# Second expert routing: rows gathered and added by an inverse slot list instead of being sent out and collected

**Profiler page.** How to read it: one execution, slowest core, us unless ns; L and a number is a source line. 1 busy time by engine, 2 the same in 40 slices (tenths; PEclk the granted TensorE clock), 3 DMA queues, 4 the chain that set the end, 5 groups by cost and what they waited for, 6 DMA issues and landing times. The chain is left out here.

```text
span 2831.2 us, 58601 instructions
## 1 busy us (share of the span) xinstructions
PE 2441.9 (86%) x18758; PEld 1902.9 (67%) x18758; DVE 1657.5 (59%) x5062; ACT 1309.8 (46%) x3319; POOL 636.0 (22%) x815
## 2 busy tenths in 40 slices
PE   5999999999999699699999999998102999999960
PEld 4777777777777599577777777775101888888850
DVE  3666666666665455366666666665632555555534
ACT  3555555555555355277777777775001333333310
POOL 0111111111121420233333333331044000000027
PEclk9999999999999799699999999998555999999985
DMA  5211100000000244100000000000011222222013
GB/s 144 88 58 48 64 15 19 15 19 15 19 15 9 69 133 134 32 17 21 20 19 20 20 20 20 20 20 17 29 48 60 82 87 88 83 76 75 30 45 109
DMA packets 109279, 135.72 MB, mean 48 GB/s; under 512 B 12541, under 2 KB 96549, under 8 KB 109093
## 3 DMA queue, kind: packets, MB, share of 16 engines
q1 hardware_dynamic: 96904, 114.86, 13.5%
q0 software_dynamic: 12288, 19.72, 2.5%
HBM read 96.82 MB, written 37.68 MB: 48 GB/s over the span
## 5 line engine op out<-in xcount | busy, mean ns | idle before, releaser
L1764 ACT ACTIVATE a_prob<-a_prob,a_low 100x361 f32<-100x361 f32 x512 | 301.0, 589 | 10.4 <-DVE a_low L2040 10.4
L2040 DVE CUSTOM_DVE_ANT_0 a_prob<-a_scores,a_mask 100x361 f32<-100x361 f32 x512 | 251.5, 528 | 92.4 <-PE a_scores L1928 74.1
L1944 PEld LDWEIGHTS a_pt<-ident,a_prob 100*121 100x121 f32 x1536 | 185.1, 186 | 139.3 <-issue 95.7
L1780 ACT ACTIVATE a_PT<-a_pt 121x600 f32<-121x600 f32 x256 | 171.9, 671 | 175.7 <-PE a_pt L1944 172.0
L1944 PE MATMUL a_pt<-ident,a_prob 100*121 100x100 f32 x1536 | 229.1, 285 | 1.6 <-ACT a_PT L1780 1.5
L1928 PE MATMUL a_scores<-a_KT,a_QT 32*100 32x361 f32 x1024 | 221.6, 510 | 5.5 <-POOL a_KT L1656 4.8
L422 ACT ACTIVATE a_prob<-a_prob,a_low 100x461 f32<-100x461 f32 x256 | 173.7, 679 | 94.9 <-DVE a_low L754 94.9
L754 DVE CUSTOM_DVE_ANT_0 a_prob<-a_scores,a_mask 100x461 f32<-100x461 f32 x256 | 153.3, 637 | 103.6 <-PE a_scores L605 96.0
L1410 DVE TENSOR_TENSOR e_sg<-e_sg,e_up 128x500 f32<-128x500 f32 x128 | 86.4, 675 | 215.7 <-ACT e_sg L1367 215.7
L1367 ACT ACTIVATE e_sg<-e_gate 128x500 f32<-128x500 f32 x128 | 75.3, 588 | 278.2 <-PE e_up L1321 263.3
L2457 POOL DMA_INDIRECT c_got<-eout,c_idx x64 | 67.5, 1055 | 596.2 <-DVE c_idx L2466 577.6
(11 more groups left out here) (310 smaller groups left out, 6778.0 us busy)
## 6 DMA issues: line engine op xcount, KB each, us to landing
a_ctx_in<-in_ctx SPq DMA_DIRECT2D x64, 256.0 KB, 2.7
e_rows<-disp SPq DMA_DIRECT2D x24, 500.0 KB
eout<-e_y SPq DMA_DIRECT2D x96, 125.0 KB
raw_up<-in_W SPq DMA_DIRECT2D x8, 1024.0 KB, 10.4
raw_down<-in_W SPq DMA_DIRECT2D x8, 1024.0 KB, 5.4
raw_up<-in_pre SPq DMA_DIRECT2D x8, 1024.0 KB, 10.4
raw_gate<-in_gate SPq DMA_DIRECT2D x8, 1024.0 KB, 12.6
raw_down<-in_post SPq DMA_DIRECT2D x8, 1024.0 KB, 14.8
```

What stands on the lines that cost most here:

```text
L1764: nc.scalar.activation(prob[:, k % 8, 0:SC], prob[:, k % 8, 0:SC], ACT.Exp, bias=low[:, k % 8:k % 8 + 1], scale=-1.0, accum_out=rsum[:, tu ...
L1780: nc.scalar.activation(PT[:, PT_SLOT[s], :, :], pt_ps[:KC1, :, 0:NC1 * S], ACT.Copy).then_inc(PT_ready, 1)
L1944: last = nc.tensor.transpose(pt_ps[:KC1, r, c * S:(c + 1) * S], prob[:, k % 8, c * KC1:(c + 1) * KC1], ident[:S, :S])
L2040: v.tensor_tensor_reduce(out=prob[:, k % 8, 0:SC], in0=scores_ps[SCORE_BANK[k]][:S, 0:SC], in1=mask[:, turn_of, :], scale=1.0, scalar=FLT_ ...
```

**Starting point.**

| what | value |
|---|---|
| time, median of 3 runs | 2833.99 us (2833.62 to 2838.41) |
| time of the profiled execution | 2832.99 us |
| span of its trace | 2831.2 us |
| PE busy | 2441.9 us (86%) |
| DVE busy | 1657.5 us (59%) |
| ACT busy | 1309.8 us (46%) |
| POOL busy | 636.0 us (22%) |
| DMA moved | 135.72 MB, 48 GB/s |

**Task.**

```python
h = x.reshape(-1, 256)                                   # 3200 tokens
probs = softmax(einsum('th,eh->te', h, router_weight))   # 8 experts
topk_probs, selected = top_k(probs, 2)
topk_probs = topk_probs / maximum(topk_probs.sum(-1), EPS)
capacity = 1000
# per expert: assignments in order of falling weight (ties by token); the first 1000 are kept
keep = slot < capacity
kept_w = where(keep, w, 0) / maximum(kept weight of the token, EPS)
expert_inputs[expert, slot] = h[token]                   # kept ones only
out_e = (einsum(in, pre) * silu(einsum(in, gate))) @ post
out = zeros.at[token].add(out_e[expert, slot] * kept_w)
x = x + out
```

**Change tried.**

`dispatch_1` and `combine_1` are gone. While it works, `attention_1` stores each batch's X rows to the output and its T rows to DRAM in token order (GpSimd's copy of T goes). At the start of `experts_1` the weights are turned to 128 partitions (16 for each expert, 200 tokens in each), the limit is found in 15 rounds of two bits with three trial values each, and running sums give each token a slot in each expert, kept ones first. For each expert, one-hot products on TensorE turn this into a list by slot of token numbers and shares: for the first expert ahead of its rows, for each later one during the first unit of the expert before it. GpSimd gathers each unit's rows by the list with four indirect DMAs and adds its results, scaled by the share as ScalarE empties PSUM, into the output in DRAM with four accumulating indirect DMAs. The adds of an expert wait for all those of the expert before. The zeroing of the slot rows during the first attention goes too.

```diff
 # attention_0, SyncE
-                with sp.Fori(0, 8) as k:
-                    load(k + 4)
-                    sp.dma_start(a["disp1"][bass.ds(k * (n1 // 8), n1 // 8)].rearrange("(p r) d -> p r d", p=NT),
-                                 res["zero"][:, None, :].broadcast_to([NT, n1 // 8 // NT, D])).then_inc(zeroed_late, 16)
+                with sp.Fori(4, 12) as b:
+                    load(b)
 # attention_1, SyncE
+                def store(b):
+                    sp.wait_ge(y_read, b + 1)
+                    sp.dma_start(dram_row(a["out"], b), row(X, b)).then_inc(x_stored, 16)
+                    sp.wait_ge(t_ready, b + 1)
+                    at = b * S
+                    dst = a["disp1"][at:at + S] if isinstance(b, int) else a["disp1"][bass.ds(at, S)]
+                    sp.dma_start(dst, t_row[:, :]).then_inc(t_stored, 16)
...
-                with sp.Fori(1, B) as b:
+                load(1)
+                load(2)
+                with sp.Fori(3, B) as b:
                     load(b)
+                    store(b - 3)
 # attention_1, VectorE: make_t
-                    wait(dve, t_kept, b)
+                    wait(dve, t_stored, 16 * b)
 # experts_1, GpSimd
+                def gather(u, k, q):
+                    wait_apart(pool, rT_done, DC * u, pool_tally)
+                    for t in range(TT):
+                        n = q * TT + t
+                        nc.gpsimd.indirect_dma_start(out=rows[:, t, :], out_offset=None, in_=tokens,
+                                                     in_offset=bass.IndirectOffsetOnAxis(ap=token_of[:, k, n:n + 1], axis=0)).then_inc(rows_in[t], 16)
+                def add_rows(u, k, q):
+                    for t in range(TT):
+                        n = q * TT + t
+                        wait_apart(pool, y_ready, TT * u + t + 1, pool_tally)
+                        nc.gpsimd.indirect_dma_start(out=out, out_offset=bass.IndirectOffsetOnAxis(ap=token_of[:, k, n:n + 1], axis=0),
+                                                     in_=y[:, t, :], in_offset=None, compute_op=ALU.add).then_inc(y_added[t], 16)
+                def body(i):
+                    for u, e, k, q, last, first_e, last_e in steps(i):
+                        if not last:
+                            if q == passes - 1:
+                                wait_apart(pool, found_read, 2 * (e + 2), pool_tally)
+                            gather(u + 1, (k + (q + 1) // passes) % 2, (q + 1) % passes)
+                        if q == 0 and not first_e:
+                            for t in range(TT):
+                                wait_apart(pool, y_added[t], 16 * u, pool_tally)
+                        add_rows(u, k, q)
 # experts_1, TensorE
+                def fold(e):
+                    pe.wait_ge(marks_ready, e + 1)
+                    for i in range(B // 4):
+                        pe.wait_ge(in_row_ready, B // 4 * e + i + 1)
+                        for j in range(4):
+                            last = mm(fold_ps[32 * j:32 * j + 32, :], marks[:, 4 * i + j, :], in_row[:S, 4 * i + j, :], start=(i == 0), stop=(i == B // 4 - 1))
+                    last.then_inc(fold_done, 1)
+                def find(e):
+                    pe.wait_ge(folded_ready, e + 1)
+                    mm(found_ps, folded[:, :], pick, start=True, stop=True).then_inc(found, 1)
 # TensorE's loop, per unit
-                        up(u, e, k)
+                        up(u, e, k, q == passes - 1 and not last_e)
                         if not last:
                             transposes(u + 1)
-                        down(u, k)
+                        if q == 0 and not last_e:
+                            pe.wait_ge(up_read, FT * (u + 1))
+                            fold(e + 1)
+                        for t in range(TT):
+                            if t == 2 and q == 0 and not last_e:
+                                find(e + 1)
+                            down(u, k, t)
 # experts_1, VectorE
+                def find_level():
+                    for n in range(BITS // 2):
+                        v.tensor_tensor(trial[:, :].bitcast(U32), bits[:, 3 * n:3 * n + 3], level[:, 0:1].bitcast(U32).broadcast_to([P, 3]), ALU.bitwise_or)
+                        v.drain()
+                        for i in range(3):
+                            last = v.tensor_scalar(reach[:, i, :], w_t[:, :], trial[:, i:i + 1], None, ALU.is_ge, ALU.add, accum_out=part[:, i:i + 1])
+                        last.then_inc(part_ready, 1)
+                        dve.wait_ge(count_done, n + 1)
+                        v.scalar_tensor_tensor(out=level[:, 1:4], in0=count_ps, scalar=CAP1 - 0.5, in1=trial[:, :], op0=ALU.is_ge, op1=ALU.mult)
+                        v.drain()
+                        v.tensor_reduce(level[:, 0:1], level[:, :], AX.X, ALU.max)
+                        v.drain()
+                def mark_rows(e, i):
+                    at = slice(4 * i, 4 * i + 4)
+                    v.tensor_tensor(in_row[:S, at, :], of_expert(row_at, e)[:, at, None].broadcast_to([S, 4, NT]),
+                                    table["slot_no"][:S, None, :].broadcast_to([S, 4, NT]), ALU.is_equal).then_inc(in_row_ready, 1)
 # VectorE's loop, per unit and f (of 8), behind the split of the hidden rows
+                            if q == 0 and not last_e:
+                                mark_rows(e + 1, f)
...
+                choose()
+                find_level()
+                give_slots()
+                dve.wait_ge(cleared, 2)
+                share_out()
+                mark(0)
+                for f in range(FT):
+                    mark_rows(0, f)
                 weights_low(0, 0, 0)
+                keep_found(0, 0)
...
 # experts_1, ScalarE, emptying y
-                            wait(act, y_stored[t % 2], 16 * (TT // 2 * u + t // 2))
+                            wait(act, y_added[t], 16 * u)
...
+                            nc.scalar.activation(y[:, t, :], y_ps[t % 2][:NT, 0:D], ACT.Copy, scale=share_of[:, k, n:n + 1]).then_inc(y_ready, 1)
```

More of the change, by code:

```diff
@@ L45 @@
 CAP1 = -(-int(1.25 * B * S * 2) // E)
+G = P // E
+RUN = B * S // G
+TINY = 1.1754943508222875e-38
+ROUND = 1.5 * 2.0 ** 23
 EPS = 1e-5
@@ L1217, in experts_1, with parts_of @@
         hid_l = sb("hid_l", [P, FT, NF], F32R)
-        y = sb("y", [NT, 2, D])
+        y = sb("y", [NT, TT, D])
+        route = sb("route", [P, ROUTE_W])
+        table, at = {}, 0
+        for name, n in ROUTE:
+            table[name] = route[:, at:at + n]
+            at += n
+        in_row = sb("in_row", [P, B, NT])
+        def parts_of(tensor, shapes):
+            flat, at, got = tensor[:, :, :].rearrange("p f n -> p (f n)"), 0, []
+            for p, *dims in shapes:
+                n = math.prod(dims)
+                names = "abc"[:len(dims)]
+                whole = flat[:p, at:at + n]
+                got.append(whole.rearrange(f"p ({' '.join(names)}) -> p {' '.join(names)}", **dict(zip(names, dims))) if len(dims) > 1 else whole)
+                at += n
+            return got
+        shifted, e_all, share, code = parts_of(y, [(S, B, E)] * 4)
+        (w_t, reach, above, within, zero, above_no, within_no, level_no, slot, pass_of, row_of,
+         row_max, e_sum, e_inv, best, both, first_at, hit, w1, W) = parts_of(in_row, [(P, RUN), (P, 3, RUN)] + [(P, RUN)] * 9 + [
+            (S, B), (S, B), (S, B), (S, 2, B), (S, B), (S, B), (S, 2, B, E), (S, 2, B), (S, E, B)])
+        trial = sb("trial", [P, 3])
+        level = sb("level", [P, 4])
+        part = sb("part", [P, 3])
+        base = sb("base", [P, 4])
+        tile_at = sb("tile_at", [S, E, B])
+        row_at = sb("row_at", [S, E, B])
+        w_kept = sb("w_kept", [S, E, B])
+        w_sum = sb("w_sum", [S, B])
+        w_inv = sb("w_inv", [S, B])
+        in_tile = sb("in_tile", [S, B, E])
+        marks = sb("marks", [S, B, 32])
+        folded = sb("folded", [P, NT])
+        token_of = sb("token_of", [NT, 2, E], U32)
+        share_of = sb("share_of", [NT, 2, E])
         rT_ps = [pb(f"rT{i}", [P, 512]) for i in range(DC)]
@@ L1222, in experts_1 @@
         y_ps = [pb(f"y{i}", [P, 512]) for i in range(2)]
-        rows_in = sem("rows_in")
+        w_t_ps = rT_ps[0][:, 0:RUN]
+        count_ps = up_ps[0][:, 0:3]
+        base_ps = up_ps[1][:, 0:4]
+        turned_ps = [g[:S, 0:2 * P].rearrange("p (j e g) -> p j e g", j=2, e=E) for g in gate_ps]
+        fold_ps = up_ps[0][:, 0:NT]
+        found_ps = up_ps[1][:NT, 0:2 * E]
+        pool_tally = res["pool_tally"]
+        route_in = sem("route_in")
+        shifted_ready = sem("shifted_ready")
+        e_ready = sem("e_ready")
+        w_ready = sem("w_ready")
+        w_turned = sem("w_turned")
+        w_t_ready = sem("w_t_ready")
+        part_ready = sem("part_ready")
+        count_done = sem("count_done")
+        sums_ready = sem("sums_ready")
+        base_done = sem("base_done")
+        place_ready = sem("place_ready")
+        place_turned = sem("place_turned")
```

(207 more changed lines are left out.)

377 lines of the change are left out of this document (55 added, 322 removed).

**Predicted.** Stages bound in turn by VectorE's short steps, GpSimd's indirect DMAs and, in the expert units, TensorE. 2834 - 115 (routing) - 86 (end) + 26 (units) = 2659 us; predicted 2657 us, range 2630 to 2690.

**Outcome.** The edit saved 6.4% of the run time.

The changed kernel takes 2654.39 us (median of 4 runs, 2653.2 to 2655.27) against 2833.8 us: a ratio of 0.9363 with an interval of 0.9347 to 0.9379. The span of the profiled execution is 2651.4 us instead of 2831.2.

What follows compares the result with a forecast made beforehand.

Steps and rivals of the forecast that it cites:

- 86 us saved at the end: Behind the last expert result: about 96 us shrink to one add, its landing and program end, about 10, saving 86.
- Routing up to the first expert product: From 1976 us to the first expert product: 204 us before, about 88 after, saving about 115 us.
- last stores, choice of experts and turning of the weights: Start of routing: attention's last stores and the choice of experts take 17 us, turning the weights 2.
- search: In routing: fifteen rounds at about 2.5 us, three trials costing little more than one; 37 us against 67 before.
- slots and shares: In routing, after the search: slots, shares and their turning take 12 us.
- one-hot rows: In routing: marks and one-hot rows of the first expert take 8 us.
- gathers and the split of the rows: End of routing, ahead of the first expert product: four gathers and the split of the rows take 10 us.
- The expert units: Where TensorE is saturated: list work adds 26 us, 3 us for each of seven experts and 5 more in the first unit.
- 3 us a list: In the expert units: products about 2 us, plus waits for ScalarE, VectorE's split and one more one-hot row; 3 us together.
- the products' price: In the expert units: a list's 32 small products cost TensorE about 2 us, from 2.23 us for 48 alike.
- 8 (3 and 5 more): In the first expert unit: 3 us for its list and 5 us more because VectorE also splits weights there.
- The strongest rival: In the 16 units: GpSimd's eight DMAs need 47 us instead of 11, 12 more per unit; 2850 us; slower 0.03.

**Why the prediction was right.**

The forecast was 2657 us (2630 to 2690); the kernel took 2654.39 us instead of 2833.8.

**Main cause: two stages that GpSimd paced, while TensorE idled, are gone.** Before, GpSimd issued 64 indirect DMAs to send rows out (82.6 us, one every 1.29 us) and 64 to collect them, most of the 96.8 us behind the last expert result. Between one and the next it waited for nothing that the profile shows. Leaving out half of the DMAs in the kernel before took 79.6 us off by itself, and sending fell from 82.6 to 41.6 us. In the changed kernel GpSimd issues 64 gathers and 64 adds under the expert products, where it is busy 209 of 581 us, and behind the last result only one add and its landing remain, 10.6 us. The forecast had 86 us saved at the end, and 86.2 is what it gave.

**Routing up to the first expert product: 115 us forecast, 119.8 measured (203.7 to 83.9).** The parts of the new stretch were nearly right one by one: last stores, choice of experts and turning of the weights 14.7 us (19 forecast), search 37.9 (37), slots and shares 11 (12), one-hot rows 6 (8), list 2 (2), gathers and the split of the rows 12 (10). The first was the largest overestimate: the attention's last stores, which it included, held nothing up. VectorE went on 0.5 us after the last logits, and only waited 2.4 us for a table. With the search at one bit a step again the kernel took 2671.3 us, so the second bit brings 17 of the 120 us. The whole search takes 37.9 us instead of 69.0, the rows no longer sent out bring 82.6 us, and some 6 us come from the rest.

**The expert units: 26 us forecast, 26.2 measured, but as the sum of two errors.** With the lists of the later experts left out the kernel took 2623.2 us: the lists cost 31 us, and the rest of the change shortens the units by 4.5 us against before (554.7 to 550.2). The forecast of 3 us a list held: from last copy to last copy, units that make a list took 37.2 us and units without one 34.0, so 3.2 us each away from the loop's turn. Of it 2.1 us were the products themselves and 0.75 us waiting; VectorE had kept up with the one-hot rows.

That the products' price came out (2 us forecast) was partly luck. It was taken from 2.23 us for 48 products of like form in the attention's tail. The row counts 48 instructions, two for each of 24 products (a list's 32 products leave 64), and that group ran at a granted clock of 0.50 (1.2 GHz). An equal group 19 us earlier ran at 1.00 (2.4 GHz), the level of the expert units, and took 1.24 us; its row, and the windows of both groups with the clock as the third number from the end:

```profile
1946.64 1.24 PE L1959 MATMUL a_tail<-a_PT,a_V 121*32 121x100 f32 x48
...
1946.60:1947.90 1.30, 1.30 (x51) 1.11 (x50) 0.42 (x2) 1.17 (x4) 0.00 (x0) 1.00 0.00 0
1965.60:1967.90 2.30, 2.26 (x49) 2.00 (x50) 0.35 (x2) 0.00 (x0) 0.00 (x0) 0.50 0.00 0
```

One slip made the price too low, the other too high. The first unit lost 6 us to its list where 8 (3 and 5 more) were forecast. What was missed is a stall of 4.7 us where TensorE's loop turns, with slower products behind it, since the granted clock fell to 0.50 from 2357.7 to 2361.1 us: some 6 us in all (before, 2.1 us were idle there and the clock stayed at 1.00). What was missed on the other side is that more of the first expert's weights is now ready ahead of its first product: ScalarE rounds all eight pieces while it idles during routing, not two, and VectorE splits three ahead of the first unit, not two. The first unit without a list reaches its first result in 27.7 us instead of 31.9. Before, TensorE waited there three times for VectorE's split of the weights (us in total, times, longest), and with the change not at all:

```profile
PE e_gate L1321 <- DVE e_w_down_l L1399: 2.7, 3, 0.9
```

**The strongest rival, with 2850 us, did not come.** It was that adds in DRAM are so slow that GpSimd paces the units, at 12 us more in each. An add does cost GpSimd more than the forecast's 1.29 us, about 2.1 us on average, but four gathers and four adds come to 13.6 us (4 x 1.27 + 4 x 2.13) of a unit's 34 to 37. With plain writes in place of the adds the kernel took 2651.2 us, 3.2 us less, which is no more than the spread of the runs. With the lists of the later experts left out and all gathers and adds kept, a unit took 33.95 us from the third on, as long as in the kernel before. The adds had to be GpSimd's: the Trainium skill, "DMA: Bandwidth & Descriptors", section "SWDGE vs HWDGE vs iDMA", lists accumulation during a transfer as a thing that only DMAs issued by GpSimd can do, and the trace agrees as far as all 64 adds lie on GpSimd's queue.

The same page's section "Rules for kernel authors" says that an accumulating DMA reads its destination and writes it later, with nothing holding the bytes in between; that is why the adds of an expert wait for those of the expert before. No run here shows a lost addition; the waits were seen only as 1.8 us of GpSimd's time.

**What stays open.** The profile names no releaser for the stall at the loop's turn. A 3 MB load of weights begins 4 us ahead of it, but in the run without lists it begins 4 us ahead of the turn too, and there TensorE does not stall. That points to the longer loop body, but it wasn't tried by itself. The DMA queues that the profile calls "instruction" point the same way. Here are their lines of the changed kernel during the stall (2353.3 to 2358.0 us) and of the run without lists from 2327 us to 2470 us, with the turn at 2338.5 us (packets, MB, share):

```profile
q8 instruction: 1, 0.02, 1.3%
...
q14 instruction: 6, 0.05, 0.1%
```

The queue q8 moved a packet inside the stall, and in the run without lists none in those 143 us. So TensorE may have waited for its instructions to be loaded again; the profile doesn't say which engine a packet was for, so this is not shown.

**What to carry to other kernels.**

Where a stage consists of one engine's indirect DMAs at a fixed price each, count them times the price, and look for a place where that engine idles beside a saturated one: here 128 of them cost some 170 us alone and nothing under the products. An inverse list, from slots to tokens, is what allows it, since each unit can then fetch its own rows and add its own results. What the list itself costs the saturated engine (3 us each here) has to be taken from that engine's stretch, and with it the waits for its inputs. A price read from a row holds for that row's granted clock and count of instructions; both have to be looked at before it is carried into a sum.

**What the runs showed of the hardware that was not expected.**

An accumulating indirect DMA of 125 rows of 1 KB occupies GpSimd for a median of 2.0 us, a plain one to the same rows 1.19 us, a gather of as many rows 1.25 us.

The list products, 100x32 weights against 125 columns into four quarters of the PSUM partitions in turn, went by at 30 ns each (56 in 1.70 us), although each record lasts 270 ns. No run here tried products in one quarter alone, but this is in line with the Trainium skill, "TensorEngine Tiling (Array Packing)", section "Key Properties", by which different tiles of the array can load weights and multiply in parallel.

At the turn of TensorE's loop the engine stood still for 4.7 us in the kernel with lists (4.9 and 5.3 us in its variants with the search at one bit a step and with plain writes), 2.1 us in the kernel before and not at all in the kernel without lists for the later experts. In the three kernels with lists the granted clock fell from 1.00 to 0.50 during the stall, in the kernel before it stayed at 1.00.
